# RWKV with a gated FFN: carries and OUT arguments on GpSimd, and round 2's scaling placed behind a norm

### Which function is being tuned?

```python
xx = jnp.pad(x, ((0, 0), (1, 0), (0, 0)))[:, :-1]
xk = x * time_mix_k + xx * (1.0 - time_mix_k)      # xv, xr likewise
k, v = xk @ Wk.T, xv @ Wv.T
sr = sigmoid(xr @ Wr.T)
w = -exp(time_decay)
def step(carry, kv):                               # along t; u is time_first
    aa, bb, pp = carry
    ww = u + kt
    q = maximum(pp, ww)
    e1 = exp(pp - q); e2 = exp(ww - q)
    y = (e1 * aa + e2 * vt) / (e1 * bb + e2)
    ww2 = pp + w
    q2 = maximum(ww2, kt)
    e1 = exp(ww2 - q2); e2 = exp(kt - q2)
    return (e1 * aa + e2 * vt, e1 * bb + e2, q2), y
x1 = layernorm(x + (sr * ys) @ Wo.T)
h = silu(x1 @ wg.T) * (x1 @ wu.T)                  # int weights, each scaled by 1/127
out = layernorm(x1 + h @ wd.T)
```

### What does the change do?

`out_arg`, `carry_max` and `carry_state` are new GpSimd functions; VectorE's versions go. ScalarE's OUT exponential waits on the new semaphore. ScalarE scales chunk 3 behind chunk 1's norm instead of ahead of it, and chunk 2's K goes into the prologue, as does its mixing. VectorE's and GpSimd's loops over rounds 3 to 6 are written out.

```diff
@@ -180,6 +180,7 @@
         pmax_ready = sem("pmax_ready")
         gap_ready = sem("gap_ready")
         args_ready = sem("args_ready")
+        out_arg_ready = sem("out_arg_ready")
         wts_ready = sem("wts_ready")
         state_carried = sem("state_carried")
         bb_ready = sem("bb_ready")
@@ -339,6 +340,24 @@
                 nc.gpsimd.tensor_tensor(den[:, h, 0:n], wts[:, OUT, h, 0:n], state[:, 1, h, 0:n],
                                         ALU.add).then_inc(den_ready, 1)
 
+            def out_arg(c, h):
+                pool.wait_ge(gap_ready, c * CH + (h + 1))
+                n = steps(c)
+                nc.gpsimd.tensor_scalar(wts[:, OUT, h, 0:n], gap[:, h, 0:n], par[:, FIRST, h:h + 1], CAP, ALU.add,
+                                        ALU.min).then_inc(out_arg_ready, 1)
+
+            def carry_max(c):
+
+                pool.wait_ge(gap_ready, (c - 1) * CH + CH)
+                n = steps(c - 1)
+                nc.gpsimd.tensor_copy(pmax[:, :, 0:1], pmax[:, :, n:n + 1]).then_inc(pmax_carried, 1)
+
+            def carry_state(c):
+
+                pool.wait_ge(num_ready_dve, c)
+                n = steps(c - 1)
+                nc.gpsimd.tensor_copy(state[:, :, :, 0:1], state[:, :, :, n:n + 1]).then_inc(state_carried, 1)
+
             def low_part(c, m):
                 pool.wait_ge(hhi_ready, c * NM + (m + 1))
                 if not first(c):
@@ -363,12 +382,22 @@
                 if ffn:
                     for m in range(NP):
                         low_part(j - 1, m)
-                if isinstance(j, int) and j == 1:
-                    mix_chunk(2, 0, (K, R))
+                if j == 1:
+                    mix_chunk(2, 0, [R])
+                if not last(j):
+                    carry_state(j + 1)
                 if ahead:
                     pool.wait_ge(rwkv_ready, j + 1)
                     diffs(j + 2)
-                    mix_chunk(j + 2, s)
+                    if j > 1:
+                        mix_chunk(j + 2, s)
+                if not last(j):
+                    out_arg(j + 1, 0)
+                    out_arg(j + 1, 1)
+                    if not last(j + 1):
+                        carry_max(j + 2)
+                if j == 1:
+                    mix_chunk(3, s)
 
             nc.gpsimd.memset(ident[:, :], 0.0).then_inc(ident_zero, 1)
             pool.wait_ge(ident_zero, 1)
@@ -378,12 +407,20 @@
                 pool.wait_ge(r0_scaled, h + 1)
                 nc.gpsimd.tensor_tensor(mix0[:, R, h, :], mix0[:, R, h, :], xt0[:, h, 0:steps(0)],
                                         ALU.add).then_inc(r0_mixed, 1)
+            pool.wait_ge(par_in, 16)
+            out_arg(0, 0)
             diffs(1)
+            out_arg(0, 1)
+            carry_max(1)
             mix_chunk(1, 1)
             pool.wait_ge(wd_in, 16)
             nc.gpsimd.tensor_copy(wd_r[:, :, :], wd_i[:, :, :]).then_inc(wd_ready, 1)
+            out_arg(1, 0)
+            out_arg(1, 1)
+            carry_max(2)
+            carry_state(1)
             diffs(2)
-            mix_chunk(2, 0, [V])
+            mix_chunk(2, 0, [V, K])
             pool.wait_ge(wide_ready, 1)
             any_wide = pool.value_load(wide[0:1, 0:1], min_val=0, max_val=1)
             with pool.If(any_wide == 1):
@@ -394,9 +431,8 @@
                     nc.gpsimd.tensor_copy(w_f32, w_int[:, :, :]).then_inc(ffn_w_f32_ready, 1)
             round_(1, 1, True, True)
             round_(2, 0, True, True)
-            with pool.Fori(3, NC - 2, 2) as j:
-                round_(j, 1, True, True)
-                round_(j + 1, 0, True, True)
+            for j in range(3, NC - 2):
+                round_(j, j % 2, True, True)
             round_(NC - 2, 1, True, False)
             round_(NC - 1, 0, True, False)
             for m in range(NP):
@@ -405,7 +441,10 @@
         @block.scalar
         def _(sc):
             def weight(c, i, h):
-                sc.wait_ge(args_ready, c * (NW * CH) + (h * NW + i + 1))
+                if i == OUT:
+                    sc.wait_ge(out_arg_ready, c * CH + (h + 1))
+                else:
+                    sc.wait_ge(args_ready, c * (2 * CH) + (h * 2 + i + 1))
                 n = steps(c)
                 nc.scalar.activation(wts[:, i, h, 0:n], wts[:, i, h, 0:n], ACT.Exp,
                                      scale=-1.0 if i == IN_OLD else 1.0).then_inc(wts_ready, 1)
@@ -514,7 +553,10 @@
                     hid_high(j - 1, NM - 2)
                     hid_high(j - 1, NM - 1)
                 if isinstance(j, int) and j == 1:
-                    scale_chunk(2, 0, (K, R))
+                    scale_chunk(2, 0, [R])
+                    first_norm(j, nxt)
+                    scale_chunk(3, s)
+                    return
                 if ahead:
                     scale_chunk(j + 2, s)
                 first_norm(j, nxt)
@@ -524,6 +566,7 @@
                 if first(j):
                     scale_chunk(2, 0, [V])
                     nc.scalar.activation(wu_r[:, :, :], wu_i[:, :, :], ACT.Copy).then_inc(wu_ready, 1)
+                    scale_chunk(2, 0, [K])
                 norm1(j)
                 if not first(j) and not last(j):
                     rstd(j - 1, mv2, lnv2, rstd2, mv2_ready, lnv2_ready, rstd2_ready)
@@ -597,12 +640,6 @@
 
         @block.vector
         def _(dve):
-            def carry_max(c):
-                if first(c):
-                    return
-                n = steps(c - 1)
-                nc.vector.tensor_copy(pmax[:, :, 0:1], pmax[:, :, n:n + 1]).then_inc(pmax_carried, 1)
-
             def running_max(c, h):
 
                 dve.wait_ge(k_ready, c * CH + (h + 1))
@@ -619,24 +656,17 @@
                 nc.vector.tensor_tensor(gap[:, h, 0:n], bank_a[:, h, 0:n], pmax[:, h, 0:n],
                                         ALU.subtract).then_inc(gap_ready, 1)
 
-            def exp_args(c, h, which=range(NW)):
+            def exp_args(c, h):
 
 
                 dve.wait_ge(gap_ready, c * CH + (h + 1))
                 n = steps(c)
-                for i in which:
-                    s = par[:, FIRST, h:h + 1] if i == OUT else decay[:, h:h + 1]
-                    nc.vector.tensor_scalar(wts[:, i, h, 0:n], gap[:, h, 0:n], s, CAP if i == OUT else 0.0, ALU.add,
+                for i in (IN_NEW, IN_OLD):
+                    nc.vector.tensor_scalar(wts[:, i, h, 0:n], gap[:, h, 0:n], decay[:, h:h + 1], 0.0, ALU.add,
                                             ALU.max if i == IN_OLD else ALU.min).then_inc(args_ready, 1)
 
             def weights_there(c, h):
                 dve.wait_ge(wts_ready, c * (NW * CH) + (NW * h + NW))
-
-            def carry_state(c):
-                if first(c):
-                    return
-                n = steps(c - 1)
-                nc.vector.tensor_copy(state[:, :, :, 0:1], state[:, :, :, n:n + 1]).then_inc(state_carried, 1)
 
             def scan_bb(c, h):
                 weights_there(c, h)
@@ -818,10 +848,9 @@
                     exp_args(1, 0)
                     norm_stats1(0)
                     range_flag()
-                    exp_args(1, 1, [IN_NEW, IN_OLD])
+                    exp_args(1, 1)
                     wide_flag()
                     norm_rows(0, x1, res1, mv1, rstd1, rstd1_ready, x1_ready, halved(0))
-                    exp_args(1, 1, [OUT])
                     x1_low(0, 0)
                     x1_low(0, 1)
                     begin_recurrence(1)
@@ -831,7 +860,6 @@
                 dve.wait_ge(stats2_ready, (j - 1) * NT + NT)
                 residual1_stats(j)
                 dve.wait_ge(stats1_ready, j * NT + NT)
-                carry_max(j + 1)
                 mean_var(j, stats1, mv1, mv1_ready)
                 mean_var(j - 1, stats2, mv2, mv2_ready)
                 running_max(j + 1, 0)
@@ -841,10 +869,9 @@
                 gaps(j + 1, 1)
                 exp_args(j + 1, 0)
                 shift_rows2(j - 1)
-                exp_args(j + 1, 1, (IN_NEW, IN_OLD))
+                exp_args(j + 1, 1)
                 x1_low(j, 0)
                 x1_low(j, 1)
-                exp_args(j + 1, 1, [OUT])
 
             def range_flag():
                 dve.wait_ge(squares_ready, 6)
@@ -859,12 +886,10 @@
                 nc.vector.tensor_scalar(wide[:, :], bank_b[0:1, 1, 0:1], 1.0, None, ALU.min).then_inc(wide_ready, 1)
 
             def begin_recurrence(c):
-                carry_state(c)
                 scan_bb(c, 0)
                 new_kv(c, 0)
 
             def next_max(c):
-                carry_max(c)
                 running_max(c, 0)
                 running_max(c, 1)
                 gaps(c, 0)
@@ -907,7 +932,7 @@
             round_(0, False, True)
             round_(1, True, True)
             round_(2, True, True)
-            with dve.Fori(3, NC - 2) as j:
+            for j in range(3, NC - 2):
                 round_(j, True, True)
             round_(NC - 2, True, True)
             round_(NC - 1, True, False)
```

### Where does the old version spend its time?

The page is one execution under the profiler, slowest core; times in us unless marked ns, Lnnn a source line. Parts: engine busy times, 40 slices in busy tenths (PEclk is TensorE's granted clock), DMA queues, the critical chain, the costliest instruction groups (busy, mean ns, idle before and its releaser), DMA issues.

```text
span 308.2 us, 4400 instructions
## 1 busy us (share of the span) xinstructions
PE 274.2 (89%) x1250; PEld 198.8 (64%) x1250; DVE 273.1 (89%) x484; ACT 217.1 (70%) x386; POOL 147.9 (48%) x123
## 2 busy tenths in 40 slices
PE   7588569942999999999999999999999999999991
PEld 5334456712689467955786477746793679868790
DVE  5999798726999999999999999999989999989673
ACT  3488577328976698659775888569865976399384
POOL 3556344647384727481739155743846172006030
PEclk9989599995899999999999999999999999999998
DMA  7902200031110400122022201030102002101003
GB/s 254 323 2 68 69 2 1 0 136 23 48 35 2 102 35 14 55 68 70 0 70 55 82 0 68 0 102 0 68 0 68 1 0 70 34 2 68 0 4 106
DMA packets 13523, 16.24 MB, mean 53 GB/s; under 512 B 704, under 2 KB 11200, under 8 KB 13504
## 3 DMA queue, kind: packets, MB, share of 16 engines
q1 hardware_dynamic: 12816, 15.48, 15.8%
q10 hardware_dynamic: 688, 0.53, 0.5%
HBM read 11.81 MB, written 4.19 MB: 52 GB/s over the span
## 4 chain that ended last, share of the span: by engine, by line
DVE 35%; PE 23%; ACT 20%; issue 15%; DMA 2%; DVEq 1%; POOL 1%; ACTq 0%; SPq 0%; POOLq 0%
DVE state L658 6%; PE bank_a L1026 5%; DVE stats L703 5%; PE bank_a L1003 4%; PE bank_b L1003 3%; DVE wts L629 3%; ACT x L433 3%; DVE res L716 3%; ACT act L484 3%; DVE pmax L612 2%; ACT wts L410 2%; PE bank_c L961 2%; DVE res L765 2%; PE bank_b L980 2%; DVE kv L652 2%
## 5 line engine op out<-in xcount | busy, mean ns | idle before, releaser
L347 POOL TENSOR_TENSOR hlo<-hid,hhi 128x512 fp32r<-128x512 f32 (+1 forms) x36 | 54.3, 1511 | 46.3 <-ACT hhi L492 46.2
L332 POOL TENSOR_TENSOR mix<-mix,xt 128x512 f32<-128x512 f32 x48 | 56.7, 1212 | 12.9 <-ACT mix L418 12.9
L418 ACT ACTIVATE mix<-dx,par 128x512 f32<-128x512 f32 x48 | 31.2, 711 | 25.3 <-POOL dx L326 25.3
L1026 PE MATMUL bank_a<-wd_r,hhi 128*128 128x256 f32 x192 | 46.5, 285 | 0.6 <-ACT act L484 0.2
L1026 PE MATMUL bank_a<-wd_r,hlo 128*128 128x256 f32 x192 | 45.2, 278 | 0.0
L339 POOL TENSOR_TENSOR den<-wts,state 128x512 f32<-128x512 f32 x14 | 16.7, 1194 | 55.7 <-DVE state L646 55.7
L492 ACT ACTIVATE hhi<-hid 128x512 fp32r<-128x512 f32 (+1 forms) x54 | 31.1, 578 | 12.4 <-DVE hid L749 12.2
L1026 PEld LDWEIGHTS bank_a<-wd_r,hhi 128*128 128x128 f32 x192 | 36.0, 188 | 3.6 <-issue 2.5
L1026 PEld LDWEIGHTS bank_a<-wd_r,hlo 128*128 128x128 f32 x192 | 36.0, 188 | 0.3 <-issue 0.2
L410 ACT ACTIVATE wts<-wts 128x512 f32<-128x512 f32 (+1 forms) x54 | 28.0, 578 | 8.5 <-DVE wts L629 8.5
L1003 PE MATMUL bank_a<-x1hi,wg_r 128*128 128x512 f32 (+1 forms) x96 | 32.0, 414 | 1.4 <-ACT act L484 0.9
(11 more groups left out here) (103 smaller groups left out, 548.1 us busy)
## 6 DMA issues: line engine op xcount, KB each, us to landing
xt<-xT SPq DMA_DIRECT2D x7, 513.0 KB, 3.7
xrow<-x SPq DMA_DIRECT2D x7, 512.0 KB, 3.8
out<-y SPq DMA_DIRECT2D x6, 512.0 KB, 2.8
wg_i<-wg SPq DMA_DIRECT2D x1, 768.0 KB, 8.6
wu_i<-wu SPq DMA_DIRECT2D x1, 768.0 KB, 10.1
wd_i<-wd SPq DMA_DIRECT2D x1, 768.0 KB, 11.8
out<-y SPq DMA_DIRECT2D x3, 256.0 KB, 2.1
xt<-xT SPq DMA_DIRECT2D x2, 257.0 KB, 2.9
```

The costliest lines, as they stand in the source:

```text
L332: nc.gpsimd.tensor_tensor(mix[:, s, i, h, 0:n], mix[:, s, i, h, 0:n], xt[:, h, 0:n], ALU.add).then_inc(mixed, 1)
L347: nc.gpsimd.tensor_tensor(hlo[:, m, 0:n], hid[:, m % NH, 0:n], hhi[:, m, 0:n].bitcast(f32), ALU.subtract).then_inc(hlo_ready, 1)
L418: nc.scalar.activation(mix[:, s, i, h, 0:n], dx[:, h, 0:n], ACT.Copy, scale=par[:, MIX + i, h:h + 1]).then_inc(dx_scaled, 1)
L1026: mm = nc.tensor.matmul(ffn[:, q, :], hp.bitcast(f32) if full else hp, w[:, m, :], start=(m == 0 and q % 2 == 0 and part is hhi), stop=(m ...
```

### How fast was the old version?

| | |
|---|---|
| median of 3 runs | 310.6 us (309.38 to 312.05) |
| profiled execution | 310.04 us, span 308.2 us |
| PE busy | 274.2 us (89%) |
| DVE busy | 273.1 us (89%) |
| ACT busy | 217.1 us (70%) |
| POOL busy | 147.9 us (48%) |
| chain that ended last | DVE 35%, PE 23%, ACT 20%, issue 15% |
| granted TensorE clock, mean | 0.962 |

### Did it help?

The edit saved 2.7% of the run time.

The change made the kernel faster: 301.81 us (301.25 to 302.27) against 310.43 us for the kernel before in the same comparison, a ratio of 0.9733 with a 95% interval of 0.9702 to 0.9763. The profiled execution's span went from 308.2 to 300.3 us.

What follows compares the result with a forecast made beforehand. VectorE and, almost equally, TensorE were taken to bind outside round 1, where chunk 3's scaling, waiting on late differences, held back the norm. Gains of 4.5 us (round 1), 4 (six rounds) and 1.5 (prologue) made 10: 300.5 us, range 296 to 305.

Steps and rivals of the forecast that it cites:

- the copy of the last maximum: Every round, VectorE: loses a copy of 0.735 us on average, which with two argument passes makes 1.8 us.
- Steady rounds: Six full rounds: VectorE's relief, less about 1 us for stretched arguments, gains 0.7 us each, 4 us.
- The way to a slower kernel that I named: Each round: GpSimd's slow argument pass and port conflicts delay exponentials and scans over 1.5 us; about 314 us, slower 0.03.
- Round 1: Round 1: with the norm first, transposes come some 9 us earlier, of which 4.5 us are kept.
- the 4 and the 1 that I gave back: Before round 2: six scalings ahead of its first silu, about 4 us; chunk 2's OUT arguments queued on GpSimd, about 1.
- OUT arguments: Every round: VectorE loses two argument passes of 0.536 us, part of its 1.8 us relief.
- Prologue: Prologue: VectorE drops a copy and several argument passes, 1.5 us.
- Written-out loops: VectorE's and GpSimd's loops over rounds 3 to 6: writing them out was taken as free.

### Why the prediction came out as it did

I forecast 300.5 us, and 301.81 us were measured against 310.43 us. The range of 296 to 305 us held the time, but several of the steps beneath it missed, in both directions. I take the start of VectorE's product num times den, once in each round, as the round's mark. Of the span's gain 1.3 us lie ahead of round 1's mark, where I had forecast 1.5; 1.7 us from there to round 2's, where I had forecast 4.5; 5.55 us in the six full rounds behind it, where I had forecast 4; and the end took 0.7 us back. That the sum came so near is luck: errors of both signs went against each other.

**The main cause is the copy of the last maximum.** In the kernel before, VectorE copied two elements per partition from the end of one chunk's maxima to the front of the next, ahead of the norm's aggregation. I priced this copy at its mean, 0.735 us, and missed that it has two lengths. In rounds 3 to 6 it took 1.06 to 1.09 us, since it waited for an elementwise sum of GpSimd's; with GpSimd between two sums the same copy took 0.17 us. Everything up to the next round's first silu hangs on that place, so each of these rounds took 32.95 us and round 2, with a short copy, 31.82 us. Rounds 3 to 6 brought 5.4 of the span's 7.9 us, and 4.5 of these are four times the 1.13 us between a long round and a short one. With only this copy put on GpSimd, and the loops written out, the kernel took 300.97 us (ratio 0.969), as much as the whole change gains, and a round took 31.82 us. With the copy of the scans' last state on GpSimd as well it took 31.60 us, whether the arguments of the OUT exponentials stood on VectorE or on GpSimd. With the loops written out and the copy left on VectorE the kernel took 306.39 us. That the copy is what made single rounds long is shown by their rows: in the ten rounds 2 to 6 of the kernel before and of the one with its loops written out, the five with a long copy took 32.86 to 32.96 us and the five with a short one 31.59 to 31.84 us, and from the copy's end to the next mark nine of the ten took 24.90 to 24.94 us (the tenth 24.67).

The Trainium skill, "SBUF — State Buffer", section "SBUF: two separate sides", says that VectorE and GpSimd share a pair of ports under an exclusive lock: of a GpSimd operation and a VectorE operation that needs the pair (one in a two-port performance mode, or with two inputs in SBUF against a GpSimd operation that reads it), whichever starts first holds it for its whole instruction, and the other is blocked. The trace agrees: 0.17 us or 1.06 us for one and the same copy, by where it falls in GpSimd's row.

**Steady rounds: the step was too small.** I said that the transposes could gain at most their 0.50 us of waiting before TensorE itself binds, and then took 0.7 us for each of six rounds, 4 us, more than that bound and without a reason. Rounds 3 to 6 gained 1.35 us each, and rounds 2 to 7 together 5.55 us. TensorE had small waits elsewhere in a round too, and all of them closed: in a long round before it was busy 32.25 of 32.94 us, and some of the FFN's groups of four matmuls started 1.03 to 1.14 us apart; after the change they start 0.93 to 0.94 us apart (behind a first step of 1.34 us in both), and it is busy 31.60 of 31.60 us. I had counted the slack at one wait only. I also gave back 1 us a round for arguments stretched by GpSimd; they grew by 0.42 us, in time that VectorE had to spare. The way to a slower kernel that I named, a GpSimd pass much slower than VectorE's, was there (2.149 us for 0.536), but it cost these rounds nothing.

**Round 1: the step was too large.** The new order scales chunk 3 behind chunk 1's norm, and chunk 2's K in the prologue. I kept 4.5 us of the 9 that the norm's earlier place frees (the 4 and the 1 that I gave back would have left 4); 1.7 us came, and even these are not its net worth. With the new order undone and the rest kept the kernel took 300.92 us (ratio 0.9717), no slower than with it. Alone in the kernel before, the order gave 1.5 us (ratio 0.9947), and there the next round lost 1.0 us again as the copy of the last maximum became long in it. I had named what goes back, the six scalings ahead of the silu and the late differences, but priced GpSimd's OUT arguments at about 1 us in all, and they take 2 us each. ScalarE waited for them 2.30 us, TensorE stood idle 3.33 us, and then ran 7 us at a granted clock of 0.51, its lower level, where a group of four matmuls starts up to 1.87 us behind the last one for 0.93 us. From the first silu to the next mark 15.35 us passed, for 13.38 us with the order undone. With chunk 3's load put ahead of another one in its queue, the first silu came 2.5 us earlier and the kernel took 299.2 us.

**OUT arguments: the sign was wrong.** I counted the two passes of 0.536 us that make the arguments of the OUT exponentials as VectorE's gain. Put back on VectorE, with all else of the change kept, the kernel took 298.73 us with the same steady rounds: their move costs about 1% (ratios of 0.9642, up to 0.97, against 0.9733, down to 0.9702).

**Prologue: the sum held, its make-up did not.** I forecast 1.5 us from a copy and argument passes that VectorE loses; round 1's mark came 1.3 us earlier. Moving only the maximum's copy brought it 4.5 us earlier (49.42 for 53.90 us; writing out the loops alone gives 53.50). In part that is the copy's own 1.05 us, and 1.5 us of two arguments, which VectorE then made ahead of GpSimd's differences and not beside them (0.87 for 2.36 us); the rest was not taken apart. The whole change gave 3.1 us of this back: with the OUT arguments returned to VectorE the mark stood 1.8 us earlier than in the whole change (50.75 for 52.56 us), with the new order undone, and so without the scaling of chunk 2's K in the prologue, 1.4 us earlier (51.19 us).

**Written-out loops: not free, but a gain.** Alone they gave 306.39 us, ratio 0.9867. In the timeline this is mostly the copy again: it started some 0.2 us sooner after the round's mark, ahead of GpSimd's next sum, and was short in three of the four rounds that had been looped, which brought 3.7 us there. Whether the loops still cost anything once the copy is on GpSimd was not tried, nor what put 0.30 us of idle time into VectorE's looped rounds.

The end grew by 0.73 us, from the last product to the end of the span. Some 0.55 us of it lie behind VectorE's last instruction (3.17 us before, 3.72 after), where only the last store runs. This stretch spread from 22.79 to 24.40 us over the kernels tried, and its cause stays open.

### What carries over to other kernels?

A tiny instruction can be the dearest on a chain when it has to wait out another engine's instruction, as the copy here did (1.06 us for 0.17): look at the least and the greatest time of one line, not at its mean, and see what the other engine was doing at each. When a single round of a loop is a microsecond shorter than its twins, find the instruction whose length differs in it before pricing anything else. And an engine that looks idle (GpSimd, 48%) is not free in the stretch where work is put on it: ask how long it takes there, and what stands behind it in its queue.

### What was not expected of the hardware?

- The same two-element copy on VectorE took 0.17 us or up to 1.09 us; a shift of 0.2 us in its start decided between the two, and so whether a whole round took 31.82 or 32.95 us.
- An addition and minimum over 128x512 f32 took 0.536 us on VectorE and 2.149 us on GpSimd, four times as long, while a sum of two tensors of that shape on GpSimd took 1.06 us at its mean in the differences.
- Behind 3.33 us of idle time TensorE's granted clock was 0.51 for 7 us, and a group of four matmuls started up to 1.87 us behind the last one, for 0.93 us at a clock of 1.00.
